# Summing the products of two node blocks in PSUM, with rows made two windows ahead in four sets, in a graph network on one core

### What is the reference?

```python
# L0: weighted sum of neighbours
msgs = edge_val[:, None] * X[edge_col]
h = jax.ops.segment_sum(msgs, edge_row, num_segments=N_NODES)
return h @ W.T + b
...
# L1: one of five layers, each followed by relu
agg = jax.ops.segment_sum(x[src], dst, num_segments=x.shape[0])
agg = agg / jnp.maximum(deg, 1.0)[:, None]
h = ALPHA * x0 + (1.0 - ALPHA) * agg
return h @ W
...
edge_index = jnp.stack([src, dst])
x = _layernorm(x + _L0_gnn_ref(x, src, dst, edge_weight, L0_gnn_W, L0_gnn_b), axis=-1)
x = _layernorm(x + _L1_gnn_ref(x, edge_index, L1_gnn_W), axis=-1)
```

### Which lines change?

Blocks are taken two at a time (`two`): the products of both blocks with a piece of their transposed weights are summed in the same PSUM bank, piece by piece in turn, and VectorE adds the sum to `h` once. Block 24 stays alone. There are four `wadj` places instead of two, and four sets of first rows instead of two; first rows are made two windows ahead, and on TensorE the piece comes between a window's first step and its further steps. The places and sets lie in the room of the first `adj` blocks, so seven blocks instead of two are written elsewhere, spilled after block 7 and loaded back when all windows are copied. The outer loops of the engines carry a hint that the branch back is taken.

```diff
-    FURTHER = 2
+    SETS, FURTHER = 4, 4
...
-    AWAY = 19
-    assert adj_start + (AWAY + 2) * BLOCK <= y_start
+    for d in range(4, NB):
+        end = adj_start + (d + 1) * BLOCK - (BLOCK // 2 if d == NB - 1 else 0)
+        assert y_start + (d - d % 2 - 4) * YBLOCK >= end - (BLOCK if d % 2 == 1 else 0)
+        assert y_start + (d - d % 2 - 2) * YBLOCK >= end
+    AWAY, NAWAY, NWADJ = 14, 7, 4
+    assert adj_start + (AWAY + NAWAY) * BLOCK <= y_start and NAWAY == 2 * (NWADJ - 1) + 1
...
+    wadj, end = [wadj0], adj_start
+    for i in range(1, NWADJ):
+        t, end = place(f"wadj{i}", (P, NB, 2, P), F16, end)
+        wadj.append(t)
+    wadj_end = end
...
+    in_adj = wadj_end
+    for n in (3, 4):
+        for rows, name, shape in ((lo_rows, "lo_rows", (P, Q, 3, P)), (key_rows, "key_rows", (P, Q, NB, WIN))):
+            t, in_adj = place(f"{name}{n}", shape, F16, in_adj)
+            rows.append((t, in_adj))
...
+    NTWO = NB // 2
+    def multiplied(two, p, i):
+        return two * 2 * NB + 2 * PIECES[p][0] + (i + 1) * len(PIECES[p])
...
+    def engine_loop(eng, first, end):
+        return nc.Fori(first, end, engines=[eng.engine], hint_back_edge=True)
...
-    def all_steps(eng, pair, side, window, one_step):
-        one_step(side, eng.snap(pair + 1), eng.snap(pair + 2), None)
+    def row_set(d, k):
+        return k % SETS, d * (WPB // SETS) + k // SETS
+    def first_step(eng, d, k, one_step):
+        s, use = row_set(d, k)
+        one_step(s, eng.snap(use + 1), eng.snap(use + 2), None)
+    def further_steps(eng, window, one_step):
         with eng.If(window[0] < window[1]):
             with eng.Fori(window[0], window[1]) as step:
                 one_step(FURTHER, eng.snap(step + 1), eng.snap(step + 2), step)
+    def still(d, k):
+        return not isinstance(d, int) or d * WPB + k < NWU
...
-            for d in range(NB - 1):
-                sp.wait_ge(wgt_copied, count(wgt_copied, (d + 1) * WPB))
-                if d == 1:
-                    sp.wait_ge(cnt_copied, count(cnt_copied, 2 * WPB))
-                    sp.dma_start(adj_dram, adj[:, 2 * AWAY:2 * AWAY + 4].rearrange("p h b c -> p (h b c)")).then_inc(adj_spilled, 16)
-                for p, blocks in enumerate(PIECES):
-                    used = d * NB + PIECES[p - SLOTS][-1] + 1 - (0 if p >= SLOTS else NB)
-                    if used > 0:
-                        sp.wait_ge(l0_done, count(l0_done, used))
+            for two in range(NTWO):
+                sp.wait_ge(wgt_copied, count(wgt_copied, (two + 1) * 2 * WPB))
+                if two == NAWAY // 2:
+                    sp.wait_ge(cnt_copied, count(cnt_copied, NAWAY * WPB))
+                    sp.dma_start(adj_dram, adj[:, 2 * AWAY:2 * (AWAY + NAWAY)].rearrange("p h b c -> p (h b c)")).then_inc(adj_spilled, 16)
+                for j in range(2 * WPB):
+                    p, i = j // 2, j % 2
+                    blocks = PIECES[p]
+                    if j >= SLOTS:
+                        sp.wait_ge(l0_done, count(l0_done, multiplied(two, p - SLOTS // 2, i)))
+                    elif two > 0:
+                        sp.wait_ge(l0_done, count(l0_done, multiplied(two - 1, p + WPB - SLOTS // 2, i)))
                     sp.dma_start_transpose(
-                        wadjT[p % SLOTS][:, 0:len(blocks)].rearrange("p b h c -> p (b h) c"),
-                        wadj[d % 2][:, blocks[0]:blocks[-1] + 1].rearrange("p b h c -> p (b h c)"),
-                    ).then_inc(wadjT_ready[p % SLOTS], 16)
+                        wadjT[j % SLOTS][:, 0:len(blocks)].rearrange("p b h c -> p (b h) c"),
+                        wadj[(two * 2 + i) % NWADJ][:, blocks[0]:blocks[-1] + 1].rearrange("p b h c -> p (b h c)"),
+                    ).then_inc(wadjT_ready[j % SLOTS], 16)
                 for i in range(SLOTS):
-                    sp.wait_ge(wadjT_ready[i], 32 * (d + 1))
+                    sp.wait_ge(wadjT_ready[i], 16 * (2 * WPB // SLOTS) * (two + 1))
+                if two == NAWAY // 2:
+                    assert 2 * (two + 2) <= AWAY
+                    sp.wait_ge(adj_spilled, 16)
                 sp.sem_inc(wadj_free, 1)
-            sp.wait_ge(adj_spilled, 16)
-            sp.dma_start(adj[:, 0:4].rearrange("p h b c -> p (h b c)"), adj_dram).then_inc(adj_back, 16)
-            sp.wait_ge(tab_used, 1)
+            sp.wait_ge(cnt_copied, count(cnt_copied, NWU))
+            sp.dma_start(adj[:, 0:2 * NAWAY].rearrange("p h b c -> p (h b c)"), adj_dram).then_inc(adj_back, 16)
...
+            def scalars(s, w, chunk, before):
+                chunk = pool.snap(chunk.with_bounds(min_val=0, max_val=NCHP - Q))
+                for q in range(Q):
+                    pool.wait_ge(key_made[s][q], before)
+                    pool.wait_ge(wh_made[s][q], before)
+                    pool.wait_ge(wl_made[s][q], before)
+                    nc.gpsimd.tensor_tensor(out=scal[:, s, q, :], in0=tab[:, chunk + q, :], in1=win_key[:, w, :],
+                                            op=ALU.subtract).then_inc(scal_ready[s][q], 1)
+            def first_scalars(d, k, chunk):
+                first_step(pool, d, k, lambda s, before, this, step: scalars(s, d * WPB + k, chunk, before))
+            def further_scalars(d, k, window):
+                further, _, chunk0, _ = window
                 shift = pool.snap(chunk0 + Q - further * Q)
-                def one_step(s, before, this, step):
-                    chunk = chunk0 if step is None else step * Q + shift
-                    chunk = pool.snap(chunk.with_bounds(min_val=0, max_val=NCHP - Q))
-                    for q in range(Q):
-                        pool.wait_ge(key_made[s][q], before)
-                        pool.wait_ge(wh_made[s][q], before)
-                        pool.wait_ge(wl_made[s][q], before)
-                        nc.gpsimd.tensor_tensor(out=scal[:, s, q, :], in0=tab[:, chunk + q, :], in1=win_key[:, w, :],
-                                                op=ALU.subtract).then_inc(scal_ready[s][q], 1)
-                all_steps(pool, pair, side, window, one_step)
-            window_scalars(0, 0, 0, load_first(pool, regs))
+                further_steps(pool, window, lambda s, before, this, step: scalars(s, d * WPB + k, step * Q + shift, before))
...
             def block_windows(d, n):
                 for k, window in enumerate(block_bounds(pool, regs, d, n)):
-                    window_scalars(d * WPB + k + 1, d * (WPB // 2) + (k + 1) // 2, 1 - k % 2, window)
-            with pool.Fori(0, NB - 1) as d:
+                    if still(d, k + 2):
+                        first_scalars(d, k + 2, window[3])
+                    if still(d, k + 1):
+                        further_scalars(d, k + 1, window)
+            with engine_loop(pool, 0, NB - 1) as d:
...
+            def copy_window(place_, slot, d, k, end):
+                s, use = row_set(d, k)
+                act.wait_ge(rows_used[s][Q - 1], use + 2)
...
-                    pair, side = d * (WPB // 2) + k // 2, k % 2
-                    copy_window(place_, slot, k, pair, side, window[0])
-                    weight_rows(pair + side, 1 - side, window)
-            def wadj_place_free(d):
-                act.wait_ge(wadj_free, count(wadj_free, d - 1))
-            weight_rows(0, 0, load_first(act, regs))
+                    if still(d, k + 2):
+                        first_step(act, d, k + 2, weight_rows)
+                    copy_window(place_, slot, d, k, window[0])
+                    if still(d, k + 1):
+                        further_steps(act, window, weight_rows)
+            def wadj_places_free(two):
+                act.wait_ge(wadj_free, count(wadj_free, two - 1))
...
+            with engine_loop(act, 1, NB // TURN) as turn:
                 for s in range(TURN):
                     d = turn * TURN + s
-                    wadj_place_free(d)
-                    block_windows(d, d, s % 2, WPB)
-            wadj_place_free(NB - 1)
+                    if s % 2 == 0:
+                        wadj_places_free(turn * (TURN // 2) + s // 2)
+                    if s < 3:
+                        place_ = act.snap((act.snap(place_reg) + s).with_bounds(min_val=0, max_val=NB - 1))
+                    else:
+                        place_ = d
+                    block_windows(d, place_, s % NWADJ, WPB)
+                act.reg_mov(place_reg, act.snap(turn * TURN + TURN))
+            wadj_places_free(NTWO)
...
-            def add_piece(d, p):
+            def add_piece(two, p):
                 for q in PAIRS[p]:
                     n = min(2, NB - 2 * q)
-                    dve.wait_ge(l0_done, count(l0_done, d * NB + 2 * q + n))
+                    last = 2 * q + n - 1
+                    done = (multiplied(two, p, 0) + last + 1 - PIECES[p][0] if not isinstance(two, int) or two < NTWO else
+                            (NB - 1) * NB + last + 1)
+                    dve.wait_ge(l0_done, count(l0_done, done))
```

(142 more changed lines are left out.)

89 lines of the change are left out of this document (43 added, 46 removed).

### What did one profiled run look like?

One profiled execution on the slowest core, in us unless ns is written; L12 is line 12 of the kernel. 1 busy time (PEld: TensorE's weight loads), 2 busy tenths in 40 slices (PEclk: granted clock), 3 DMA queues, 4 the chain that ended last, 5 costly groups with the idle time before them and its releaser, 6 DMA issues.

```text
span 1516.4 us, 32569 instructions
## 1 busy us (share of the span) xinstructions
PE 1396.9 (92%) x8328; PEld 784.5 (52%) x8329; DVE 952.7 (63%) x2902; ACT 609.9 (40%) x1700; POOL 193.1 (13%) x730
## 2 busy tenths in 40 slices
PE   3777899999999999899889999999999999999996
PEld 2422455555555555555544555555555555555553
DVE  6566799999999989999866765221222222223445
ACT  1467777777777767677551111111111111110000
POOL 2422222222221211111230000000000000000000
PEclk9999999999999999999999999999999999999998
DMA  3000243233333334344341001001111011131013
GB/s 112 1 0 1 44 105 60 57 62 66 67 70 73 77 71 82 73 82 88 106 148 35 25 25 37 28 28 37 37 37 37 19 37 37 37 114 35 31 37 103
DMA packets 188886, 84.33 MB, mean 56 GB/s; under 512 B 161520, under 2 KB 187417, under 8 KB 188348
## 3 DMA queue, kind: packets, MB, share of 16 engines
q1 hardware_dynamic: 188732, 82.66, 22.5%
HBM read 31.90 MB, written 11.40 MB: 29 GB/s over the span
## 4 chain that ended last, share of the span: by engine, by line
PE 70%; DVE 11%; issue 8%; ACT 7%; DVEq 1%; ACTq 1%; POOLq 1%; POOL 0%; DMA 0%; SPq 0%
PE ps L1180 41%; PE ps L1074 6%; PE ps L1071 5%; PE ps L1157 5%; PE ps L1077 5%; PE ps L1099 5%; DVE h L838 4%; ACT lo_rows L597 2%; ACT wadj L610 2%; DVE lo_rows L823 1%; DVE key_rows L825 1%; PE ps L543 1%; DVE lo_rows L829 1%; ACT adj L613 1%; ACT h L650 1%
## 5 line engine op out<-in xcount | busy, mean ns | idle before, releaser
L1180 PE MATMUL ps<-adj,xs 128*128 128x448 f16 x3430 | 662.6, 354 | 5.0 <-POOL xs L525 2.6
L1180 PEld LDWEIGHTS ps<-adj,xs 128*128 128x128 f16 x3430 | 336.4, 98 | 315.7 <-issue 10.5
L1099 PE MATMUL ps<-y,wadjT 128*128 (+1 forms) x1850 | 235.9, 273 | 13.3 <-DVE h L838 5.6
L1071 PE MATMUL ps<-key_rows,lo_rows 128*128 128x400 f16 x658 | 221.3, 336 | 26.5 <-DVE key_rows L825 20.7
L597 ACT ACTIVATE lo_rows<-lo_rows,scal 128x128 f16<-128x128 f16 x658 | 231.1, 398 | 29.6 <-DVE lo_rows L823 29.4
L1074 PE MATMUL ps<-key_rows,lo_rows 128*128 128x400 f16 x658 | 222.0, 337 | 21.2 <-ACT lo_rows L597 10.4
L980 DVE TENSOR_TENSOR mean<-ps,inv 128x448 f32<-128x448 f32 x70 | 43.6, 623 | 296.6 <-PE ps L1180 292.9
L695 ACT ACTIVATE hT<-x0T 128x448 f16<-128x448 f32 x70 | 40.4, 577 | 461.9 <-DVE x0T L982 461.9
L1077 PE MATMUL ps<-key_rows,lo_rows 128*128 128x400 f16 x658 | 220.3, 335 | 0.9
L1099 PEld LDWEIGHTS ps<-y,wadjT 128*128 128x128 f16 x1850 | 171.3, 98 | 78.8 <-issue 26.7
L490 POOL TENSOR_TENSOR scal<-tab,win_key 128x4 f32 (+1 forms) x658 | 147.1, 227 | 508.0 <-ACT lo_rows L597 300.3
(11 more groups left out here) (127 smaller groups left out, 751.8 us busy)
## 6 DMA issues: line engine op xcount, KB each, us to landing
x0T<-x0T_scratch SPq DMA_DIRECT2D x35, 448.0 KB, 3.8
inv<-inv_scratch SPq DMA_DIRECT2D x28, 224.0 KB, 3.8
x_scratch<-h SPq DMA_DIRECT2D x5, 640.0 KB, 2.9
x0T_scratch<-x0T_ring SPq DMA_DIRECT2D x25, 128.0 KB, 2.2
h<-x_scratch SPq DMA_DIRECT2D x1, 3200.0 KB, 11.4
h<-in_x SPq DMA_DIRECT2D x1, 3072.0 KB
wadjT<-wadj SPq DMA_TRANSPOSE x192, 2.7
adj_scratch<-adj SPq DMA_DIRECT2D x1, 1600.0 KB, 5.8
```

The source lines that it names most:

```text
L1071: nc.tensor.matmul(ps[:, CNT + side, 0:NB * WIN], lo_rows[s][:, q, 0, :], keys, start=first, stop=True, skip_group_check=True)
L1099: last = nc.tensor.matmul(to, wadjT[p % SLOTS][:, b - PIECES[p][0], a, :], y[:, d * 2 + c, :], start=(n == 0), stop=(n == len(products) - 1))
L1180: last = nc.tensor.matmul(ps[:, AGG + n % 2 * 2 + k, 0:GW], xs[:, layer % 2, b, c, k * P:(k + 1) * P], adj[:, g * GH:(g + 1) * GH, b, :], ...
```

### How long did it take before?

| What | Value |
|---|---|
| time, median of 3 runs | 1516.9 us (1516.84 to 1517.0) |
| profiled execution, its own time | 1518.17 us |
| its span in the profile | 1516.4 us |
| mean granted clock of TensorE | 0.989 of full speed |
| busy over the span: TensorE (PE), VectorE (DVE), ScalarE (ACT) | 1396.9, 952.7, 609.9 us |
| busy in 200 to 700 us: PE, DVE, ACT | 469.7, 477.0, 361.2 us |
| busy in 60 to 160 us: PE, DVE, ACT | 77.1, 63.1, 66.1 us |
| busy in 900 to 1500 us: PE, DVE, ACT | 600.0, 184.6, 67.1 us |

### What happened to the run time?

Run time stayed within half a per cent, down by 0.4%.

The changed kernel takes 1511.14 us (1510.68 to 1512.54, five runs) against 1516.9 us before (1516.76 to 1520.25, five runs): a ratio of 0.996, 95% interval 0.9949 to 0.9972. That is 5.8 us faster, where 40 us were forecast and the range began at nearly 15 us.

The account below looks back on a forecast made before the run. The prediction took VectorE to bind the window stage, with TensorE the limit after the change. Its terms, -57 - 8 + 13 + 7 + 5 = -40 us, gave 1477 us, range 1450 to 1502.

Parts of the forecast that it names:

- The windows: Window stage: 57 us less from 200 to 700 us, and about 8 us less in the loops before 200 us.
- The first step: Window stage, 200 to 700 us: VectorE binds, busy 477 of 500 us; halving its additions to h removes about 80 us.
- The rows did come late: Window stage near 600 us: TensorE needs 2.00 us a window but takes 2.47 us for the next because rows come late.
- TensorE at 94% of its pace: Window stage after the change: TensorE, about 418 us of work, becomes the limit; at 94% of it 443 instead of 500 us.
- own way to the other side: Window stage: PSUM banks held and late transposed blocks keep 2.47 us per window, losses cost 25 us: about 1540 us; slower 0.08.
- the further steps before 200 us: Loops of further steps before 200 us: rows made ahead and hinted branches give about 8 us.
- The spill: Spill grows from 1.6 to 5.6 MB, 5.8 to about 20 us; transposes queue behind it, TensorE stands perhaps 13 us.
- Products left after the last window: After the last window: products start one block later, so more of them remain, about 7 us lost.
- The load back: After the last window: the load back grows to some 20 us and may hold the aggregation by 5 us.

### Why was the prediction wrong?

Of the 40 us that were forecast, 34 did not come. The windows were to bring 65 us, 8 before 200 us and 57 from there on; they brought 36.0 us, which is the lead of 23.9 us at the last window and the 12.1 us that the spill took from it. So 29 us are missing in the windows, and there two steps of the prediction failed.

**It took the busiest engine for the one that binds.** The first step said that VectorE, busy 477 of 500 us, limits the window stage, so that half of its additions to h, some 80 us, would come off until TensorE is the limit: minus 57 us there. That step failed at its premise. With half of the additions cut to 2 of 256 columns in the old order, the kernel took 1516.4 us instead of 1516.9 us, though VectorE had 62 us less to do in 200 to 700 us. The rows did come late, as the prediction said, but they were late on ScalarE. By the rows of the trace, what bound was a ring of two engines: TensorE's window, ScalarE's copies, ScalarE's scaling of the next rows, TensorE's next window. It takes 2.38 us from copy to copy, and 2.38 us is also the median from window 96 to 192. VectorE's load filled the time beside it. That VectorE's load did not bind is shown; that this ring did is read from rows, for no run broke it in the old order. The Trainium skill, "Perfetto Trace Analysis", Identifying the Most-Contended Engine, reads the bottleneck of Vector and Scalar from occupancy; here the measurement differs, for VectorE had the highest occupancy and taking 62 us off it changed nothing. The Trainium skill, "Perfetto Trace Analysis", Optimization Strategy, asks which semaphore an engine waits for in its gaps, and here these waits do lead to the ring. In 200 to 700 us of the kernel before, ScalarE's copies waited longest for TensorE's last matmul of a window, and TensorE's weight loads for ScalarE's scaling (us in total, times, longest):

```profile
ACT wadj L610 <- PE ps L1077: 128.4, 164, 2.1
...
PEld ps L1074 <- ACT lo_rows L597: 53.8, 137, 0.5
```

**It let TensorE inherit the limit.** The prediction had TensorE at 94% of its pace in the new stage. In fact the new order closed another ring. ScalarE scales the rows of the window two ahead before it copies the present one; VectorE makes those rows only after the low half of the window before, which needs ScalarE's copy. From copy to copy that is 2.44 us, so from window 96 to window 192 the kernel went from 258.5 to 253.1 us only. This is the main cause of the small gain, and it is shown: with nothing but ScalarE's copy put ahead of the scaling, the same windows took 224.8 us, 2.00 us each in the median, which is the time that the prediction had read for TensorE's own work in a window. The whole kernel took 1493.7 us instead of 1511.1 us. The prediction's own way to the other side, in which the windows keep their pace while the losses are paid, comes near to what these late windows did, but it gave PSUM banks and late transposes as the reason.

**What the change did bring came early, by the same order that costs later.** From window 16 to window 67, where windows have about two steps, the change saved 21.3 us (179.8 to 158.5 us). No part of it does that alone: with the emptied additions in the old order these windows took 180.0 us, with every addition doubled in the new order 174.0 us, and with ScalarE's copy put ahead of the scaling in the new order 175.2 us, so that 16.7 of the 21.3 us are gone. What the new place of the products on TensorE and the hint on the loops bring was not run apart. The prediction looked for the further steps before 200 us and put 8 us there, where the lead at window 16 was only 2 us.

**In the new order the additions do count.** With each addition of a two-block sum followed by a second one that serves nothing, the changed kernel took 1579.7 us, 68 us more. The new order has the additions between rows and low half, inside the ring; the old one had them behind the low half, outside it. So what the two-block sums save on VectorE was worth nothing in the old order, and in the new one a doubled load costs much. What a changed kernel with one addition for each block would take was not run.

**Of the losses one transfer was missed, and two were larger than put.** The spill: 13 us were forecast for transposes that queue behind it; it cost 12.1 us at the last window and 9.0 us of the end, as its split into seven parts shows. Products left after the last window: 7 us forecast. The last window came 23.9 us earlier than before, but the first norm's statistics, which need the products of its five blocks, only 13.2 us earlier (728.7 against 741.9 us): 10.7 us lost, with TensorE waiting for transposes between pieces. The load back: 5 us forecast for the aggregation that waits for it. The larger part came by a transfer that the prediction did not follow, the 256 KB weight matrix issued 0.4 us behind it: ScalarE's first norm moved from 741.9 to only 738.1 us, another 9.4 us lost. Turning those two transfers round took the kernel from 1511.1 to 1505.4 us, and then the load back itself held the aggregation. It is issued at 718.8 us, 20.7 us after the last window's copy, because SyncE first issues the last transposes and waits for them; in the kernel before it was 9.3 us (731.3 after 722.0 us). What an earlier issue would bring was not run. The Trainium skill, "DMA: Bandwidth & Descriptors", Queues, rings and completion order, states that each DMA engine takes the descriptors of one ring in order; the trace agrees, for the small load landed 17.0 us after its issue, with the 5.6 MB ahead of it, and 7.1 us when 1.6 MB were ahead.

**The sum.** 23.9 us in hand at the last window (the spill's loss already in it), less 10.7 us for left-over products and transposes, less 9.4 us for the weight load, leaves 3.8 us at the first norm; by the end of the profiled span it is 6.2 us, and 5.8 us by the measured times. Where the last 2 us come from was not followed. With the copy first, the spill in parts and the weight load ahead, all three, the kernel took 1478.8 us, within 0.3 us of what the three single gains of 17.4, 9.0 and 5.7 us add up to. That this is near the forecast of 1477 us is chance: those three edits are not in the change that was forecast.

### What carries over to other kernels?

Before a busy engine is relieved, follow one item through the timeline from an instruction to the same instruction of the next item: if a chain over two engines already takes the item's whole period, relieving a third engine brings nothing, however full it looks (here 62 us less on an engine busy 95% of the time). When work is made further ahead, look at where it lands in each engine's order, since work for item k+2 placed in front of the hand-over of item k closes a new ring. A transfer that grows delays what is issued behind it on its queue (here a 256 KB load landed after 17.0 instead of 7.1 us), so list the transfers that follow it and who waits for them.

### What did the runs show of the hardware?

After TensorE had stood 9.4 us behind the spill its granted clock was 0.50 of full speed (1.2 GHz), and for about 5.5 us its matmuls of 400 columns started 0.33 us apart instead of 0.17 us; that stand thus cost more than its length, by an estimate from these starts some 2.7 us more. The seven-block spill of 5.6 MB landed in 16.6 us, against 5.8 us for 1.6 MB. As seven parts between the transposes it left no idle time above 1.08 us on TensorE in 330 to 372 us, where the one transfer had left 9.4 us.
